# Transposed x beside the key weights, columns first, positions counted on GpSimd, and four transfers that wait

**Profiler page.** One profiled execution on the slowest core, in us unless ns is written; L12 is line 12 of the kernel. 1 busy time (PEld: TensorE's weight loads), 2 busy tenths in 40 slices (PEclk: granted clock), 3 DMA queues, 4 the chain that ended last, 5 costly groups with the idle time before them and its releaser, 6 DMA issues.

```text
span 119.6 us, 4028 instructions; the slowest of 8 cores (114.8 to 119.6 us)
## 1 busy us (share of the span) xinstructions
PE 95.5 (80%) x1662; PEld 64.4 (54%) x1662; DVE 75.2 (63%) x154; ACT 67.4 (56%) x111; POOL 48.4 (40%) x131
## 2 busy tenths in 40 slices
PE   6239999799979686899996897769389879886960
PEld 2028567678646443665854593349246646555720
DVE  5049997041457999947895164698663699853061
ACT  4014504614626568958699963273962795989300
POOL 8997084935225933541405121340621324320011
PEclk9999999999999999779999999999955899999996
DMA  2699703448083084700000000000000000000001
GB/s 76 163 261 263 291 21 129 138 125 147 3 218 53 3 268 115 156 0 5 0 0 5 0 5 0 0 0 5 0 0 0 0 5 0 5 3 5 0 0 44
DMA packets 6033, 7.52 MB, mean 63 GB/s; under 512 B 688, under 2 KB 5440, under 8 KB 5952
## 3 DMA queue, kind: packets, MB, share of 16 engines
q1 hardware_dynamic: 5552, 6.47, 21.0%
q0 software_dynamic: 176, 0.66, 1.3%
q10 hardware_dynamic: 288, 0.15, 0.7%
HBM read 5.55 MB, written 1.70 MB: 61 GB/s over the span
## 4 chain that ended last, share of the span: by engine, by line
PE 58%; DVE 12%; ACT 10%; issue 8%; DMA 6%; POOL 3%; SPq 1%; POOLq 1%; DVEq 0%
PE pv L479 15%; DVE negmax L739 9%; DMA early<-in_early_dram 6%; PE ps L457 5%; PE ps L385 5%; ACT probs L671 5%; PE ps L413 4%; PE ps L438 4%; PE ps L555 3%; PE ps L534 3%; PE ps L528 3%; PE ps L525 2%; PE ps L568 2%; PE ps L593 2%; PE ps L579 2%
## 5 line engine op out<-in xcount | busy, mean ns | idle before, releaser
L671 ACT ACTIVATE probs<-ps 128x1024 f32<-128x1024 f32 x36 | 35.5, 1023 | 12.6 <-PE ps L457 7.3
L739 DVE TENSOR_REDUCE negmax<-ps 128x2 f32<-128x1024 f32 (+1 forms) x39 | 38.2, 1025 | 5.8 <-PE ps L385 5.6
L479 PE MATMUL pv<-probs,vp 128*32 128x128 f32 (+1 forms) x640 | 21.3, 279 | 0.9 <-issue 0.9
L479 PEld LDWEIGHTS pv<-probs,vp 128*32 128x32 f32 x640 | 16.5, 115 | 4.0 <-issue 2.3
L964 POOL TENSOR_TENSOR rs<-ms,minushalf 128x1 f32<-128x1 f32 x10 | 5.7, 569 | 29.6 <-DVE ms L792 19.6
L385 PE MATMUL ps<-kstC,qst 64*128 64x512 bf16 x32 | 6.6, 426 | 4.0 <-ACT probs L671 2.0
L668 ACT ACTIVATE qst<-ps,cols 128x512 bf16<-128x512 f32 x8 | 5.5, 687 | 7.5 <-PE ps L555 7.5
L555 PE MATMUL ps<-qs,sel 128*128 128x128 bf16 x96 | 7.4, 229 | 1.1 <-DVE qs L768 0.5
L363 PE MATMUL ps<-idle 128*128 128x512 bf16 x18 | 7.0, 464 | 1.1 <-DVE idle L699 1.0
L949 POOL TENSOR_SCALAR mcap<-negmax 128x4 f32<-128x4 f32 x8 | 1.8, 224 | 14.8 <-DVE negmax L739 14.7
L555 PEld LDWEIGHTS ps<-qs,sel 128*128 128x128 bf16 x96 | 6.1, 103 | 2.6 <-issue 0.9
(11 more groups left out here) (147 smaller groups left out, 171.4 us busy)
## 6 DMA issues: line engine op xcount, KB each, us to landing
sel<-in_c_sel_dram SPq DMA_DIRECT2D x1, 768.0 KB, 10.0
kstB<-k_parts_B SPq DMA_DIRECT2D x4, 192.0 KB, 4.2
kstC<-k_parts_C SPq DMA_DIRECT2D x4, 192.0 KB, 3.9
rows<-in_vectors_dram POOLq DMA_DIRECT2D x1, 640.0 KB, 8.7
feed<-in_feed_dram SPq DMA_DIRECT2D x1, 512.0 KB, 6.0
cross<-in_last_dram SPq DMA_DIRECT2D x1, 384.0 KB, 8.0
k_parts_B<-ksB SPq DMA_DIRECT2D x1, 384.0 KB, 2.6
k_parts_C<-ksC SPq DMA_DIRECT2D x1, 384.0 KB, 2.9
```

Source lines behind the costliest of these rows:

```text
L479: mm = nc.tensor.matmul(pv[32 * j:32 * j + 32, t, dst:dst + n], vp[i][:, 2 * t + c if s == "A" else c, 4 * quad + j, :], probs[t][:, src:s ...
L671: ins = nc.scalar.activation(probs[t][:, n * 1024:(n + 1) * 1024].rearrange("p (g n) -> p g n", g=2), src, ACT.Exp, scale=SCALE)
L739: return nc.vector.tensor_reduce(dst[..., n:n + 1], src, AX.X, ALU.max, negate=True)
```

**Old kernel.**

| what | number |
|---|---|
| measured, median of 3 runs | 122.92 us (122.07 to 124.62) |
| profiled execution, device time | 121.46 us |
| its span on the slowest core (core 1) | 119.6 us; the 8 cores 114.8 to 119.6 |
| granted TensorE clock, mean over the span, by core | 0.948 on core 1; 0.933 to 0.999 |
| PE, DVE, ACT, POOL busy | 80%, 63%, 56%, 40% of the span |
| filler matmuls at the start | 0.98 to 3.72 us |
| transpose of x starts, its copy starts | 7.41 us, 8.11 us |
| first key projection, first masked scores start | 8.62 us, 12.43 us |
| POOL: third values fill (1.82 + 1.20) | 3.02 us |
| POOL: context, power and product (1.05 + 1.04) | 2.09 us |
| POOL: folded weights | 0.61 us |
| POOL: key parts of stage B (1.15 + 0.61 + 1.17) | 2.93 us |
| POOL: last weights and mask (1.77 + 0.61) | 2.38 us |
| POOL: these five together | 11.03 us |
| first normalized rows (x, by DVE) start | 32.43 us |
| stage B's first maxima scores (PE, L385) start | 37.06 us |

**Reference program.**

```python
def layer(x, mem):                       # first block
    s = q @ k.T / sqrt(8) + slope[h] * (j - i)      # x on itself
    s = where((j <= i) & (i - j < 64), s, -1e9)     # window of 64 keys
    x = layernorm(x + softmax(s) @ v @ swo + sbo, g1, be1)
    x = layernorm(x + mha(x, mem, cwq.., cwo) + cbo, g2, be2)
    return layernorm(x + gelu(x @ w1 + b1) @ w2 + b2, g3, be3)

def last(x, mem, mask):                  # second block
    q, k, v = rmsnorm(x, g_q) @ Wq, rmsnorm(mem, g_c) @ Wk, rmsnorm(mem, g_c) @ Wv
    return rmsnorm(x + softmax(where(mask, q @ k.T / sqrt(8), -inf)) @ v @ Wo, g_out)
```

**Patch.** x is also given transposed: each core gets one array `first` of 448 columns (64 of zeros, x transposed, the self attention's key weights) and `second` with the query and value weights. The step XT of stage A goes away, with its transpose and copy. `first` is the first transfer of SP's queue; the untransposed x moves behind the context and the cross weights. `second` and the identity follow the columns on ACT's queue. The positions are no longer loaded; POOL counts them with an iota. Eight fillers stand ahead of K instead of six ahead of XT. Four transfers and some POOL work wait: SP issues `last` and `sel` only when XA0.1's scores are there, POOL makes the bias columns and the second values fill after K's DVE step, and issues the vectors only when XA1.0's scores are there. DVE's fill of mparts moves from before K to the step CN.

```diff
--- before.py
+++ after.py
@@ -61,7 +61,7 @@
 
 
 ORDER = """
-XTA@0+6 KA@0 QA@1 VZC VA@2 CN CTB@5 XA0.0@34 XA0.1@01 WFB XA1.1@56 KB@2 MA0@1 XA1.0@34 SA0.0@56 SA0.1@01 PA0.0 PA0.1
+KA@0+8 QA@1 VZC VA@2 CN CTB@5 XA0.0@34 XA0.1@01 WFB XA1.1@56 KB@2 MA0@1 XA1.0@34 SA0.0@56 SA0.1@01 PA0.0 PA0.1
 LWC MA1@6 PA0.2 PA0.3 HB@0 RA0 BO@6 DA0@0 SA1.0@12 WA0@0 SA1.1@45 PA1.0 OA0@0 CTC@6 PA1.1 PA1.2 NA0 PA1.3 RA1
 DA1@5+1 XTB0@6 QB0@1+1 WA1@0 OA1@0 NA1 QSB0.0@6 KC@0 xB0.1@45 xB0.0@23 XTB1@6 VB@1 QB1@6 QSB0.1@0 xB0.2@45 QSB1.0@6
 XB0.3@30 QSB1.1@1 XB0.5@24 xB0.4@56 mB0.0@3 SB0.1@01+1 mB0.1@2 XB0.7@34 SB0.0@01 xB0.6@56 SB0.3@23 xB1.0@01 mB0.2@4
@@ -182,7 +182,8 @@
         x = [sb(f"x{i}", [P, QT, D]) for i in range(4)]
         xn = sb("xn", [P, QT, D])
         cin, cn = sb("cin", [P, CT_N, D]), sb("cn", [P, CT_N, D])
-        x_pad = sb("x_pad", [P, PAD + LQ])
+        first, second, cols = sb("first", [P, PAD + LQ + P]), sb("second", [P, 2 * P]), sb("cols", [P, 31])
+        x_pad = first[:, 0:PAD + LQ]
         xT = [sb(f"xT{t}", [P, P]) for t in range(QT)]
         ctxT = {s: sb(f"ctxT{s}", [P, LK]) for s in "BC"}
         qr, qs = sb("qr", [P, QT, P]), sb("qs", [P, QT, 3, P], BF16)
@@ -205,10 +206,9 @@
 
 
         ident, marks = sb("ident", [P, P]), sb("marks", [P, 3 * P], BF16)
-        early, place = sb("early", [P, 3 * P]), sb("place", [P, LQ])
+        place = sb("place", [P, LQ])
         cross, feed = sb("cross", [P, 9 * P]), sb("feed", [P, 2 * FF])
-        cols = sb("cols", [P, 31])
-        w_self = early[:, :].rearrange("p (i n) -> p i n", n=P)
+        w_self = [second[:, 0:P], first[:, PAD + LQ:], second[:, P:2 * P]]
         identb, band, first_band = (marks[:, i * P:(i + 1) * P] for i in range(3))
         sel = sb("sel", [P, LOCAL, 3, P], BF16)
         w_cross = cross[:, 0:6 * P].rearrange("p (i n) -> p i n", n=P)
...
@@ -298,12 +299,11 @@
 
         @block.sync
         def _(sp):
-            sp.dma_start(x[0][:, :, :], a["x"].rearrange("(t p) d -> p t d", p=P)).then_inc(x_loaded, 16)
-            sp.dma_start(ident[:, :], a["c_ident"]).then_inc(ident_loaded, 16)
-            sp.dma_start(early[:, :], a["early"]).then_inc(early_loaded, 16)
+            sp.dma_start(first[:, :], a["first"]).then_inc(first_loaded, 16)
             sp.dma_start(marks[:, :], a["c_marks"]).then_inc(marks_loaded, 16)
             sp.dma_start(cin[:, :, :], a["ctx"].rearrange("(t p) d -> p t d", p=P)).then_inc(ctx_loaded, 16)
             sp.dma_start(cross[:, 0:3 * P], a["cross"]).then_inc(cross_loaded, 16)
+            sp.dma_start(x[0][:, :, :], a["x"].rearrange("(t p) d -> p t d", p=P)).then_inc(x_loaded, 16)
 
             def stack_k(s):
 
@@ -323,6 +323,7 @@
                                      ).then_inc(k_stacked[s], 16)
 
             load_extra(sp, "B")
+            sp.wait_ge(dve_filled, DVE_AT["X", "A", 0, 1] + 1)
             sp.dma_start(cross[:, 3 * P:], a["last"]).then_inc(last_loaded, 16)
             sp.dma_start(sel[:, :, :, :].rearrange("p l i n -> p (l i n)"), a["c_sel"]).then_inc(sel_loaded, 16)
             stack_k("B")
@@ -492,11 +493,6 @@
                     for i in range(2):
                         mm = nc.tensor.matmul(dst[:, i * D:(i + 1) * D], bvb[:, i, :], wo[:, i, :], start=True,
                                               stop=True)
-                elif name == "XT" and s == "A":
-                    pe.wait_ge(x_loaded, 16)
-                    pe.wait_ge(ident_loaded, 16)
-                    for tile in range(QT):
-                        mm = nc.tensor.transpose(dst[:, tile * P:(tile + 1) * P], x[0][:, tile, :], ident[:, :])
                 elif name == "XT":
                     at, src = ("A", x[1]) if s == "B" else ("PRE", xn)
                     pe.wait_ge(norm_steps[t], NORMED[at] if s == "B" else NORM_AT[at] + 2)
@@ -504,6 +500,7 @@
                 elif name == "CT":
                     if s == "B":
                         pe.wait_ge(ctx_loaded, 16)
+                        pe.wait_ge(ident_loaded, 16)
                     else:
                         pe.wait_ge(context_normed, 1)
                     for c in range(CT_N):
@@ -511,15 +508,18 @@
                                                  ident[:, :])
                 elif name in ("Q", "K", "V"):
                     if s == "A":
-                        pe.wait_ge(early_loaded, 16)
+                        pe.wait_ge(first_loaded, 16)
+                        if name != "K":
+                            pe.wait_ge(second_loaded, 16)
                     elif s == "B":
                         pe.wait_ge(cross_loaded, 16)
                         if name == "Q":
                             pe.wait_ge(fold_made, 1)
                     else:
                         pe.wait_ge(w_last_made, 3)
-                    source = ("XT", s, t, 0) if name == "Q" or s == "A" else ("CT", s, None, 0)
-                    pe.wait_ge(act_emptied, ACT_AT[source] + 1)
+                    if s != "A":
+                        source = ("XT", s, t, 0) if name == "Q" else ("CT", s, None, 0)
+                        pe.wait_ge(act_emptied, ACT_AT[source] + 1)
                     if name == "Q":
                         src = x_pad[:, PAD:] if s == "A" else xT[t][:, :]
                         mm = nc.tensor.matmul(dst[:, 0:LQ if s == "A" else P], w_of[s][0], src, start=True, stop=True)
@@ -527,8 +527,6 @@
                         src = x_pad[:, PAD:] if s == "A" else ctxT[s][:, :]
                         mm = nc.tensor.matmul(dst[:, 0:KEYS[s]], w_of[s][1], src, start=True, stop=True)
                     else:
-                        if s == "A":
-                            pe.wait_ge(pad_set, 1)
                         for c in range(4):
                             src = x_pad[:, c * BLK:c * BLK + P] if s == "A" else ctxT[s][:, c * P:(c + 1) * P]
                             mm = nc.tensor.matmul(dst[:, c * P:(c + 1) * P], src, w_of[s][2], start=True, stop=True)
@@ -613,7 +611,8 @@
         @block.scalar
         def _(act):
             act.dma_start(cols[:, :], a["cols"]).then_inc(cols_loaded, 16)
-            act.dma_start(place[:, :], a["c_place"].to_broadcast([P, LQ])).then_inc(place_loaded, 16)
+            act.dma_start(second[:, :], a["second"]).then_inc(second_loaded, 16)
+            act.dma_start(ident[:, :], a["c_ident"]).then_inc(ident_loaded, 16)
             act.wait_ge(half_set, 1)
             nc.scalar.copy(spare[:, :], minushalf[:, :])
 
@@ -626,10 +625,7 @@
                 act.wait_ge(act_filled, ACT_AT[step.key] + 1)
                 src = banks_of(step.key)
                 if name == "XT":
-                    if s == "A":
-                        ins = nc.scalar.copy(x_pad[:, PAD:], src[:, 0:LQ])
-                    else:
-                        ins = nc.scalar.copy(xT[t][:, :], src[:, 0:P])
+                    ins = nc.scalar.copy(xT[t][:, :], src[:, 0:P])
                 elif name == "CT":
                     ins = nc.scalar.copy(ctxT[s][:, :], src)
                 elif name == "Q" and s == "A":
@@ -698,7 +694,6 @@
         def _(dve):
             nc.vector.memset(idle[:, :], 0.0).then_inc(idle_set, 1)
             nc.vector.memset(minushalf[:, :], -0.5).then_inc(half_set, 1)
-            nc.vector.memset(x_pad[:, 0:PAD], 0.0).then_inc(pad_set, 1)
             nc.vector.memset(zero[:, :], 0.0).then_inc(zero_set, 1)
             nc.vector.memset(kz[:, :, 0:PAD], 0.0).then_inc(k_pad_set, 1)
             for t in range(QT):
@@ -707,7 +702,7 @@
             def key_places():
 
                 dve.wait_ge(cols_loaded, 16)
-                dve.wait_ge(place_loaded, 16)
+                dve.wait_ge(place_set, 1)
                 for j in range(SLOTS):
                     nc.vector.tensor_scalar(kplace[:, j, :], place[:, :], slot_slope[:, j:j + 1], slot_k[:, j:j + 1],
                                             ALU.mult, ALU.add).then_inc(place_made, 1)
@@ -721,8 +716,6 @@
                                                    cms[:, c:c + 1]).then_inc(context_steps, 1)
 
             key_places()
-            for t in range(QT):
-                nc.vector.memset(mparts[t][:, :, :], 0.0).then_inc(mparts_set, 1)
 
             def own_maxima(step):
 
@@ -883,6 +876,8 @@
                 elif splits(step):
                     split(step)
                 elif name == "CN":
+                    for tile in range(QT):
+                        nc.vector.memset(mparts[tile][:, :, :], 0.0).then_inc(mparts_set, 1)
                     context_means()
 
 
@@ -924,12 +919,16 @@
                 pool.wait_ge(mask_loaded, 16)
                 nc.gpsimd.tensor_scalar(kmask[:, :], kmu[:, :], -NEG, NEG, ALU.mult, ALU.add).then_inc(mask_made, 1)
 
+            nc.gpsimd.iota(place[:, :], [[1, LQ]], base=-(LQ // 2), channel_multiplier=0,
+                           allow_small_or_imprecise_dtypes=True).then_inc(place_set, 1)
             values_ones(0)
 
 
             pool.dma_start(kmu[:, :], a["mask"]).then_inc(mask_loaded, 16)
```

(21 more changed lines are left out.)

**Forecast.** The prediction took arrivals to set the first 12 us; a 3.8 us earlier start, partly given back on GpSimd, leaves 2.3 to 2.5 us: 122.9 - 2.4 = 120.5 us, range 118.6 to 122.8.

**Outcome.** The edit cost 2.8% of the run time.

The changed kernel took 126.08 us (median of 4 runs, 125.62 to 127.29), the kernel before 123.77 us in the same runs (122.07 to 124.66). The ratio is 1.028, with a 95% interval of 1.018 to 1.038: slower by 2.8%.

The account below looks back on a forecast made before the run.

Parts of the forecast that it names:

- a first stage that starts 3.8 us earlier: At the kernel's start: VectorE's first maxima begin near 11 us instead of 14.90, a gain of 3.8 us.
- gives 1.4 us back on GpSimd: GpSimd's work moved behind the first maxima delays the residual, leaving 2.3 to 2.5 us of the 3.8 us gain.
- The strongest path to slower: Vectors, behind 1.1 MB of held-back transfers, and the key stack land some 5 us late, giving 125.6 us; slower had chance 0.04.
- the context near 8 us: At the start: the context, now third in its queue instead of fifth, lands near 8 us.
- the first masked scores start near 8.7 us: On TensorE, after the context's arrival: the first masked scores start near 8.7 us, not 12.43.
- the first normalized rows: After the first add, two bias operations and the power: these rows move from 32.43 to about 30.1 us.
- Behind that I see nothing changed but the clock: After the first normalized rows and the stacked keys: nothing else changes, and the clock moves a us either way.
- The first transfer: At the start: transposed x and the key weights, 224 KB in one transfer issued first, land near 4.5 to 5 us.
- what was forecast, 2.3 to 2.5 us: The part of the 3.8 us earlier start that is left at the first normalized rows.
- GpSimd's residual: Ahead of the first add: the residual starts near 27.8 us, although it began at 27.03 us before.
- the first add: After the residual: the first add, at 30.61 us before, can start at about 28.3 us.

**Why the prediction was wrong.**

The prediction was 120.5 us (118.6 to 122.8), by a first stage that starts 3.8 us earlier and gives 1.4 us back on GpSimd. Measured were 126.08 us against 123.77 us, a ratio of 1.028 (1.018 to 1.038). The strongest path to slower that it named, late vectors and late stacked keys at 125.6 us, has nearly the time but was not the cause.

**The main cause: held-back transfers and the earlier start make TensorE stand still, and it then runs at half clock.** With nothing but the waits of these transfers put into the kernel before, the time was 127.86 us beside 121.36 us, a ratio of 1.053 (1.043 to 1.064). With those waits taken out of the changed kernel it was 122.10 us beside 121.36 us, and with 8 filler matmuls ahead of the context's transposes besides, 123.62 us, a ratio of 1.005 (0.993 to 1.018). So the held-back transfers make up the loss, and what is left of the change brings the slowest core nothing that can be measured.

**How they cost time.** TensorE's instructions come from memory too, in blocks of 16 KB: the instruction queue has 13 packets and 0.21 MB in the whole run, for 3324 matmuls and weight loads. The last weights, the selection matrix and the vectors, 1.8 MB in all, now move just when the next block is due. On core 1 the vectors' packets ran up to 21.0 us, the block's packet started at 20.8 us, and TensorE stood still for 3.92 us in the midst of one run of alike matmuls; before it was 0.86 us. On six cores the pause was 2.82 to 6.12 us, each time at the same matmul, the first of its block, 128 matmuls with their weight loads behind the first of the block before it. In the kernel before, the block's packet started 0.70 to 0.77 us after TensorE had begun that earlier block, on all eight cores; now it was 3.35 to 6.41 us on these six, and in both kernels the matmuls went on 1.25 to 1.57 us after the packet's end. The clock then fell from 2.4 to 1.2 GHz: 32 matmuls of the values product took 1.08 us and not 0.65 us. The Trainium skill, in Runtime: NRT & Kernel Launch, Instruction fetch mechanics, says that code is fetched in 16 KiB blocks over a DMA queue of its own and that crossing a block is "mostly hidden". The block size agrees with the trace; nearly hidden it was only in the kernel before, with 0.58 to 0.86 us, and after the change the measurement decides.

**The slowest core lost its clock earlier, for the context.** The prediction put the context near 8 us, had the first masked scores start near 8.7 us and gave this wait no cost; on core 0 they started at 10.15 us. On the eight cores its transposes could start between 7.1 and 9.6 us, while TensorE had run out of work at 6.3 to 7.4 us. Core 0, the slowest, waited 2.21 us, fell to half clock at 9 us and stayed there up to 33 us. From the first masked scores to the first normalized rows it took 28.6 us and not 20.0 us, which turns a start that was 2.3 us earlier into rows that were 6.3 us later. With 8 filler matmuls in this wait and the transfers still held back, no core lost its clock up to 20 us; but then every core met the code pause, and the time was 126.02 us beside 121.36 us. The Trainium skill, in TensorE: Matmul & The Clock Gate, Part 1, says that the throttled state is the default and that activity releases it. The 0.50 behind each long pause agrees; the release does not, as core 0 was busy without a break from 10 to 30 us and had 0.50 all the while, and the measurement decides.

**The step that failed** is the sentence "Behind that I see nothing changed but the clock, which can move a us either way". The clock was treated as noise. On the slowest core it was the largest loss, with half clock from 9 to 33 us; averaged over the cores between 14 and 40 us the granted clock was 1.00 before and 0.81 after. It fell behind TensorE's own pauses, and the change moved those. And the code blocks were in no term of the sum, though the page before lists their queue and the timeline shows the pause of 0.86 us.

**What was right.** The first transfer landed even earlier than said, 3.4 us and not 4.5 to 5. Where a core kept its clock, the first stage gained what was forecast, 2.3 to 2.5 us. With only the vectors held back, four cores kept it so far and had their first normalized rows at 28.66 to 29.82 us, on average 29.1; before, the seven cores that kept it had them at 30.97 to 32.45 us, on average 31.6. Core 3 of the four had GpSimd's residual at 26.56 us (forecast 27.8), the first add released by it at 27.13 us (28.3), the first normalized rows at 28.95 us (30.1). The give-back on GpSimd is real there: the add waited 4.38 us for the residual. In the changed kernel itself GpSimd's residual came on core 1 at 27.49 us, near the forecast, but the add waited for TensorE until 31.16 us, and on core 0 it waited for TensorE too. The late landing of the vectors and of the stacked keys, the strongest path to slower in the prediction, did not show as a wait of TensorE in the profiled core.

**What stays open.** Neither the vectors alone nor the other two alone made the pause of both. With the vectors alone held, the pause was at most 1.45 us and the time 126.62 us, since the context came late; with the other two alone, pauses of up to 4.95 us stood at an earlier block of code and the time was 124.76 us; both are beside 123.42 us for the kernel before. The traces explain the short pauses of the first: the other two transfers had landed by 14.1 us on the cores that met a pause there, and the block's packet started at most 1.0 us after TensorE had begun the block before it, before the vectors' packets or within 0.2 us of their first. Not every wait costs the clock, either: in the kernel before, core 1 waited 3.69 us for the identity matrix and kept it. Why core 5 of the changed kernel waited 2.49 us for the context and kept its clock, while core 0 lost it after 2.21 us, no run shows. The positions counted on GpSimd and the moved fills were not run by themselves.

**What to carry to other kernels.**

Before transfers are moved out of the start, look where TensorE's code blocks are due (the instruction queue in the profile, and pauses marked "issue" amid alike matmuls), and keep large transfers away from there. An earlier start is worth its time only if TensorE doesn't then wait for the next thing: price each new wait with the half clock that can follow it, and put fillers where a wait can't be removed. With eight cores, one that loses its clock takes the gain of the other seven.

**What was not expected of the hardware.**

- Half clock can last far longer than the pause that brought it, and with TensorE busy. With only the vectors held back, core 0 had 26.00 us of 26.00 busy from 14 to 40 us, all of it at 0.50.
- Cores of one program part widely by this: in that run core 0 took 125.4 us and cores 3, 5 and 6 took 114.8 us, with the same instructions.
- In the seven profiled executions of the changed kernel and of the experiments, 26 pauses for code ahead of 34 us took 1.82 to 6.12 us, and half clock followed every one. Shorter ones went either way: with nothing held back, core 4 kept its clock behind a pause of 1.18 us, and core 6 lost it behind one of the same length.
